# New beats for the loads and casts of `y`, and a new order of the work, in a two-layer graph attention kernel

**Profile.** How to read it: one execution, slowest core, us unless ns; L and a number is a source line. 1 busy time by engine, 2 the same in 40 slices (tenths; PEclk the granted TensorE clock), 3 DMA queues, 4 the chain that set the end, 5 groups by cost and what they waited for, 6 DMA issues and landing times.

```text
span 120.1 us, 3497 instructions; the slowest of 8 cores (117.0 to 120.1 us)
## 1 busy us (share of the span) xinstructions
PE 108.9 (91%) x1052; PEld 91.7 (76%) x1052; DVE 102.4 (85%) x291; ACT 94.4 (79%) x242; POOL 51.3 (43%) x60
## 2 busy tenths in 40 slices
PE   4978989999998998969998993999999999999990
PEld 3655443789997997959997983997998796767980
DVE  0599999999999956789989938776999999899972
ACT  1747899999999999968999999875799992775000
POOL 5065453363841480602505199691093399100000
PEclk9999999999999999999999999999999999999999
DMA  2799999999999998610242688869053008900002
GB/s 64 166 274 166 298 354 177 266 293 247 256 345 290 240 293 213 166 49 0 25 85 82 150 173 74 100 64 89 9 51 42 0 0 59 73 4 0 5 0 87
DMA packets 15381, 16.01 MB, mean 133 GB/s; under 512 B 2947, under 2 KB 13060, under 8 KB 15364
## 3 DMA queue, kind: packets, MB, share of 16 engines
q1 hardware_dynamic: 10800, 13.11, 40.3%
q0 software_dynamic: 4128, 2.36, 20.1%
q10 hardware_dynamic: 436, 0.33, 0.8%
HBM read 17.89 MB, written 0.26 MB: 151 GB/s over the span
## 4 chain that ended last, share of the span: by engine, by line
PE 49%; DMA 23%; ACT 9%; issue 6%; DVE 5%; SPq 4%; POOL 1%; DVEq 0%; ACTq 0%; POOLq 0%
DMA adj<-adjT 16%; PE O L485 7%; PE S L452 7%; PE S L454 6%; PE S L453 6%; PE O L490 6%; PE O L494 5%; PE O L492 5%; DMA keys<-yT 5%; PE S L442 5%; ACT wts L657 4%; SPq L323 3%; DMA x_res<-x_own 2%; ACT wts L671 2%; ACT rows L544 1%
## 5 line engine op out<-in xcount | busy, mean ns | idle before, releaser
L885 DVE TENSOR_TENSOR wts<-adj,wts 128x1024 f32<-128x1024 f32 x32 | 38.8, 1217 | 3.2 <-ACT wts L664 2.4
L485 PE MATMUL O<-rows,wts 128*128 128x129 f32 x240 | 29.2, 276 | 0.8 <-DVE wts L885 0.8
L452 PE MATMUL S<-q_T,keys 128*128 128x256 f16 (+1 forms) x96 | 27.9, 290 | 1.6 <-DMA keys<-yT 1.2
L485 PEld LDWEIGHTS O<-rows,wts 128*128 128x128 f32 x240 | 27.9, 191 | 1.7 <-issue 1.4
L664 ACT ACTIVATE wts<-S,key_scale 128x256 f32<-128x256 f32 (+1 forms) x52 | 23.3, 537 | 7.1 <-PE S L454 7.0
L454 PE MATMUL S<-q_T,keys 128*128 128x256 f16 (+1 forms) x96 | 27.9, 290 | 0.0
L453 PE MATMUL S<-q_T,keys 128*128 128x256 f16 (+1 forms) x96 | 27.9, 290 | 0.0
L490 PE MATMUL O<-vals,wts 128*128 128x129 f16 x136 | 23.9, 221 | 1.2 <-DVE wts_lo L892 1.2
L657 ACT ACTIVATE wts<-S,key_scale 128x256 f32<-128x256 f32 (+1 forms) x52 | 23.4, 549 | 0.6 <-PE S L442 0.6
L494 PE MATMUL O<-vals,wts_lo 128*128 128x129 f16 x136 | 23.9, 219 | 0.0
L492 PE MATMUL O<-vals,wts 128*128 128x128 f16 x136 | 23.9, 218 | 0.0
(11 more groups left out here) (104 smaller groups left out, 163.2 us busy)
## 6 DMA issues: line engine op xcount, KB each, us to landing
adj<-adjT SPq DMA_DIRECT2D x16, 512.0 KB, 15.2
rows<-y_keys SPq DMA_DIRECT2D x8, 256.0 KB, 4.9
rows<-x_keys SPq DMA_DIRECT2D x7, 256.0 KB, 6.1
keys<-yT POOLq DMA_DIRECT2D x14, 128.0 KB, 6.1
y_T<-yT SPq DMA_DIRECT2D x2, 256.0 KB, 14.4
vals<-y_keys POOLq DMA_DIRECT2D x4, 128.0 KB, 5.2
out<-x_res ACTq DMA_DIRECT2D x2, 128.0 KB, 1.8
x_res<-x_own SPq DMA_DIRECT2D x1, 192.0 KB, 2.8
```

The source lines that it names most:

```text
L452: nc.tensor.matmul(o, k[:, 0, :], q[:, 0, :], start=True, stop=False)
L485: last = nc.tensor.matmul(o, wts[i % SLOTS][:, c], rows[:, t0 + j, 0:D + 1], start=first and j == 0 and u % HALF == 0, stop=final and j == ...
L885: nc.vector.tensor_tensor(w, adj[:, t0:t0 + n, u0 * P:(u0 + un) * P], w, ALU.mult).then_inc(wts_ready, 1)
```

**Old kernel.**

| what | value |
|---|---|
| median of 3 runs (lowest, highest) | 123.96 us (121.47, 190.5) |
| the profiled execution: its time, its span | 121.96 us, 120.1 us |
| spans of the 8 cores | 117.0 to 120.1 us |
| granted TensorE clock of the cores | 0.997 to 1.000 |
| busy: TensorE matmul, VectorE, ScalarE, GpSimd | 108.9, 102.4, 94.4, 51.3 us |
| busy share of the DMA engines, from 10 to 40 us, from 40 to 50, from 50 to 60 | 0.99 to 1.01, 0.92, 0.14 |
| issue of a cast by GpSimd (`cast_yT`), median | 0.60 us |
| from the issue of an adjacency piece to its landing, median | 15.2 us |
| last adjacency piece asked for, its landing by the chain | 32.5 us, 51.3 us |

**Computes.**

```python
def _L0_gnn_ref(x, A_shape, W, bias, b):        # layer 0
    y = jnp.linalg.norm(x, axis=-1, keepdims=True)
    A = x @ x.T / (y @ y.T)
    A = jnp.tanh(A * b / 8.0) * 8.0
    A = jnp.exp(A) * A_shape                    # A_shape is adj, 4096 x 4096
    A = A / jnp.sum(A, axis=-1, keepdims=True)
    return (A @ x) @ W.T + bias

def _L1_gnn_ref(x, y, adj):                     # layer 1
    cos = _l2norm(x) @ _l2norm(y).T
    P = jax.nn.softmax(cos + (1.0 - adj) * -1e10, axis=-1)
    return 0.5 * (P @ y) + 0.5 * x

h = jnp.maximum(_layernorm(x, axis=-1), 0.0)    # x is 4096 x 128
x = x + _L0_gnn_ref(h, adj, W, bias, b)
h = jnp.maximum(_layernorm(x, axis=-1), 0.0)
x = x + _L1_gnn_ref(h, y, adj)                  # y is 4096 x 128
```

**Patch.** Only the tables of beats change; every function, tile and transfer is what it was. What changes in the order around the loads:

- SyncE: `yT` of group 0 goes from before the last three adjacency pieces to behind all of them, `y` of group 0 from behind 11 pieces to behind 10, and `yT` of group 1 from before `w` and `y` of group 3 to behind both. `y` of group 1 now comes behind `yT` of group 0.
- GpSimd: the first cast of `yT` comes behind `inv_x` of group 4, not of group 1; the casts of groups 2 and 3 come before `inv_x` of groups 6 and 7, that of group 4 before `inv_y` of group 0. `add_yT` of group 2 comes before `len_1(0)`. `len_1(1)` comes behind the casts of group 7, both `cast_yv` and `add_yT` of group 5; `rstd_1` of both halves comes behind it.
- ScalarE: `negate_yT` of group 2 comes right behind `copy_att_T(0)` and no longer behind `split_q1(0)`.
- TensorE: the products of steps 0 and 1 come before the scores of step 4, and the products of step 11 come behind the scores of step 15.

```diff
--- before.py
+++ after.py
@@ -50,86 +50,86 @@
...
 TENSOR_AT = dict(
-    warm=[-48, -28, 8, 8],
...
-    turn_att=[110, 138],
-    project=[117, 141],
-    turn_q1=[127, 156],
-    products=[38, 44, 48, 52, 59, 69, 74, 81, 92, 100, 102, 117, 122, 124, 127, 133, 146, 154, 174, 184, 201,
-        202, 209, 214, 214, 224, 241, 263, 264, 272, 291, 300],
+    warm=[-54, -39, -13, -4],
...
+    turn_att=[112, 137],
+    project=[116, 138],
+    turn_q1=[125, 159],
+    products=[25, 28, 43, 48, 54, 59, 75, 87, 96, 106, 107, 123, 123, 124, 125, 128, 158, 158, 171, 182, 194,
+        206, 213, 220, 228, 242, 255, 268, 269, 270, 270, 277],
 )
...
 SCALAR_AT = dict(
-    negate_yT=[None, None, 125, 125, 134, 150, 174, 187],
-    negate_yv=[None, None, None, None, None, None, 184, 209],
...
-    exps=[8, 17, 38, 40, 43, 44, 59, 60, 74, 77, 82, 93, 98, 112, 112, 121, None, None, None, None, None, None,
+    negate_yT=[None, None, 110, 122, 126, 140, 166, 166],
+    negate_yv=[None, None, None, None, None, None, 176, 185],
...
+    exps=[8, 8, 28, 29, 43, 47, 51, 61, 75, 87, 94, 96, 99, 118, 118, 120, None, None, None, None, None, None,
         None, None, None, None, None, None, None, None, None, None],
...
-    split_yv=[86, 89, 125, 133, 146, 205, None, None],
-    square_y=[None, None, 124, 125, 136, 186, 198, 200],
-    copy_att=[97, 131],
-    copy_att_T=[100, 133],
-    split_q1=[124, 159],
...
+    split_yv=[67, 108, 127, 127, 132, 189, None, None],
+    square_y=[None, None, 122, 125, 139, 149, 183, 199],
+    copy_att=[105, 131],
+    copy_att_T=[109, 135],
+    split_q1=[124, 157],
...
 )
...
 VECTOR_AT = dict(
...
-    low_yT=[61, 88, None, None, None, None, None, None],
-    low_yv=[84, 84, 124, 128, 141, 223, None, None],
...
-    sum_y=[44, 84, None, None, None, None, None, None],
-    max_y=[64, 87, 121, 128, 141, 178, 186, 202],
-    low=[None, None, None, None, None, None, None, None, None, 75, 81, None, None, None, 112, 122, None, None,
-        150, 159, 174, 176, 179, 185, 199, 208, 209, 227, 238, 238, 240, None],
...
-    max_1=[107, 137],
-    make_q1=[119, 141],
-    low_q1=[120, 144],
-    half_1=[144, 289],
...
+    low_yT=[93, 123, None, None, None, None, None, None],
+    low_yv=[58, 96, 124, 124, 129, 222, None, None],
...
+    sum_y=[66, 90, None, None, None, None, None, None],
+    max_y=[83, 103, 122, 123, 139, 151, 190, 199],
+    low=[None, None, None, None, None, None, None, None, None, 79, 86, None, None, None, 119, 122, None, None,
+        146, 157, 161, 179, 179, 197, 213, 223, 223, 223, 233, 241, 241, None],
...
+    max_1=[109, 141],
+    make_q1=[119, 142],
+    low_q1=[121, 145],
+    half_1=[174, 266],
...
 )
...
 POOL_AT = dict(
-    add_yT=[None, None, 99, 133, 167, 213, 226, 262],
-    add_yv=[None, None, None, None, None, None, 291, 299],
-    cast_yT=[-34, 22, 44, 57, 84, 141, 141, 212],
-    cast_yv=[None, None, None, None, None, None, 173, 233],
...
-    inv_x=[-69, -35, -28, -7, -7, 15, 24, 50],
-    inv_y=[58, 64, 122, 174, 188, 240, 240, 298],
-    rstd_1=[137, 238],
-    len_1=[86, 180],
+    add_yT=[None, None, 73, 144, 144, 260, 276, 297],
+    add_yv=[None, None, None, None, None, None, 299, 300],
+    cast_yT=[4, 20, 27, 30, 65, 103, 159, 177],
+    cast_yv=[None, None, None, None, None, None, 204, 243],
...
+    inv_x=[-61, -28, -27, -19, -3, 6, 38, 42],
+    inv_y=[65, 76, 148, 189, 272, 290, 297, 298],
+    rstd_1=[272, 272],
+    len_1=[75, 269],
 )
...
 DMA_AT = dict(
-    x=[None, -70, -69, -69, -69, -68, -45, -21],
-    adj=[-63, -35, -21, -21, -21, -21, -12, 35, 35, 35, 39, 44, 46, 116, 116, 116],
-    w=[166],
-    y=[40, 122, 127, 183, 225, 247, 257, 258],
-    yT=[76, 146, None, None, None, None, None, None],
+    x=[None, -69, -69, -69, -69, -59, -39, 45],
+    adj=[-55, -40, -40, 23, 34, 51, 51, 51, 72, 111, 125, 139, 139, 140, 140, 141],
+    w=[193],
+    y=[122, 186, 209, 209, 263, 269, 275, 276],
+    yT=[150, 261, None, None, None, None, None, None],
 )
...
```

More of the change, by code:

```diff
@@ L52 @@
 TENSOR_AT = dict(
-    warm=[-48, -28, 8, 8],
-    turn_keys=[None, 15, 15, 31, 45, 55, 69, 71],
-    turn_att=[110, 138],
-    project=[117, 141],
-    turn_q1=[127, 156],
-    products=[38, 44, 48, 52, 59, 69, 74, 81, 92, 100, 102, 117, 122, 124, 127, 133, 146, 154, 174, 184, 201,
-        202, 209, 214, 214, 224, 241, 263, 264, 272, 291, 300],
+    warm=[-54, -39, -13, -4],
+    turn_keys=[None, 0, 10, 18, 41, 54, 60, 65],
+    turn_att=[112, 137],
+    project=[116, 138],
+    turn_q1=[125, 159],
@@ L69 @@
-    split_q0=[-16],
-    copy_keys=[None, 5, 13, 24, 43, 47, 60, 67],
-    exps=[8, 17, 38, 40, 43, 44, 59, 60, 74, 77, 82, 93, 98, 112, 112, 121, None, None, None, None, None, None,
+    negate_yT=[None, None, 110, 122, 126, 140, 166, 166],
+    negate_yv=[None, None, None, None, None, None, 176, 185],
+    square_x=[None, None, None, 29, 30, 48, None, None],
+    rectify_x=[None, None, 5, None, None, None, None, None],
+    split_x=[None, None, None, None, None, None, 50, 54],
+    copy_q0=[-48],
@@ L72 @@
+    split_q0=[-1],
+    copy_keys=[None, 4, 11, 13, 40, 48, 56, 64],
+    exps=[8, 8, 28, 29, 43, 47, 51, 61, 75, 87, 94, 96, 99, 118, 118, 120, None, None, None, None, None, None,
         None, None, None, None, None, None, None, None, None, None],
     split_yT=[None, None, None, None, None, None, None, None],
-    split_yv=[86, 89, 125, 133, 146, 205, None, None],
-    square_y=[None, None, 124, 125, 136, 186, 198, 200],
-    copy_att=[97, 131],
-    copy_att_T=[100, 133],
-    split_q1=[124, 159],
@@ L79 @@
-    values_0=[-25],
+    split_yv=[67, 108, 127, 127, 132, 189, None, None],
[3 more added lines that the diff above has]
+    split_q1=[124, 157],
+    values_0=[-26],
 )
 VECTOR_AT = dict(
-    low_keys=[None, None, -7, 7, 31, 33, None, None],
-    low_yT=[61, 88, None, None, None, None, None, None],
-    low_yv=[84, 84, 124, 128, 141, 223, None, None],
-    low_q0=[-27],
-    stats_x=[None, -69, -43, -42, -28, -10, 2, 15],
-    mean_x=[None, -62, -38, -36, -21, 0, 6, 17],
@@ L98 @@
[L98 to L102, removed]
-    max_1=[107, 137],
-    make_q1=[119, 141],
-    low_q1=[120, 144],
-    half_1=[144, 289],
[L107 to L112, removed]
+    low_keys=[None, None, 10, 20, 33, 41, None, None],
+    low_yT=[93, 123, None, None, None, None, None, None],
+    low_yv=[58, 96, 124, 124, 129, 222, None, None],
@@ new lines @@
+    low_q0=[-19],
+    stats_x=[None, -68, -60, -57, -50, -47, 15, 23],
+    mean_x=[None, -61, -56, -56, -45, -38, 17, 25],
+    var_x=[-70, -60, -51, -49, -37, 7, 22, 33],
+    norm_x=[None, -51, -50, -4, 11, 26, 36, 41],
+    square_x=[None, -34, 1, None, None, None, 48, 52],
+    low_x=[None, None, None, None, None, None, 46, 46],
+    scale_x=[-56, -2, 16, 25, 40, 49, 54, 54],
+    sum_y=[66, 90, None, None, None, None, None, None],
+    max_y=[83, 103, 122, 123, 139, 151, 190, 199],
+    low=[None, None, None, None, None, None, None, None, None, 79, 86, None, None, None, 119, 122, None, None,
+        146, 157, 161, 179, 179, 197, 213, 223, 223, 223, 233, 241, 241, None],
@@ L113 @@
+    sum_1=[93, 128],
+    residual=[97, 130],
+    stats_1=[97, 134],
+    mean_1=[99, 135],
+    square_1=[103, 140],
+    max_1=[109, 141],
+    make_q1=[119, 142],
+    low_q1=[121, 145],
+    half_1=[174, 266],
+    base_1=[267, 269],
+    centre_1=[99, 137],
+    var_1=[103, 136],
+    make_q0=[-64],
+    take_b=[-65],
+    take_bias=[-1],
 )
 POOL_AT = dict(
-    add_yT=[None, None, 99, 133, 167, 213, 226, 262],
-    add_yv=[None, None, None, None, None, None, 291, 299],
-    cast_yT=[-34, 22, 44, 57, 84, 141, 141, 212],
@@ L119 @@
-    cast_yv=[None, None, None, None, None, None, 173, 233],
-    rstd_x=[-64, -52, -42, -37, -27, -9, 3, 10],
-    inv_x=[-69, -35, -28, -7, -7, 15, 24, 50],
-    inv_y=[58, 64, 122, 174, 188, 240, 240, 298],
-    rstd_1=[137, 238],
-    len_1=[86, 180],
+    add_yT=[None, None, 73, 144, 144, 260, 276, 297],
+    add_yv=[None, None, None, None, None, None, 299, 300],
+    cast_yT=[4, 20, 27, 30, 65, 103, 159, 177],
+    cast_yv=[None, None, None, None, None, None, 204, 243],
+    rstd_x=[-59, -59, -58, -31, -29, -26, -25, 6],
```

**Predicted.** TensorE was taken to bound the kernel, so only its gaps could be won or widened. The terms -0.9 - 1.1 + 0.6 + 0.4 gave -1.0 us, from 121.5 to 122.0 down to about 120.7 us, range 118.2 to 123.6.

**After the run.** The kernel now needs 0.81% more time.

The changed kernel took 122.78 us in the median of 20 runs (121.61 to 123.4), the kernel before 122.31 us beside it. The ratio is 1.0081 with a 95% interval of 1.0054 to 1.0107: a small slowdown, clear of noise, where a gain of 1 us was forecast. The ratio is larger than that of the two medians, 1.004, because it leaves out slow executions, those over 1.5% above the fastest of the same kernel: 7 of the 20 of the kernel before and none of the changed one. The profiled execution took 123.35 us.

A forecast was written before the change was run, and what follows sets the result against it.

The forecast's parts named there:

- three gaps of TensorE: TensorE's waits near the change: 0.9 us off at the adjacency, 1.1 us off at layer 1's start; losses 0.6 and 0.4 us.
- The adjacency wait: Layer 0, last adjacency piece: VectorE waits 0.9 us, products behind it 1.2 us; 256 KB less ahead takes 0.9 us off.
- The second gap: Start of layer 1: scores wait 1.2 us for group 2's low keys; the earlier negation takes 1.1 us off.
- The two losses of the sum: y of group 3 behind step 11's products, 0.6 us on; GpSimd's three more issues ahead of second-half query lengths, 0.4 us on.
- The range: Whole kernel: the forecast time of 120.7 us lies from 118.2 to 123.6 us.
- within 2%: Whole kernel: the time stays within 2% of the kernel before; chance 0.56.
- The strongest way to the other side: 2.6 us and 1.8 us paid in full, gains only half, VectorE still ahead of layer 1's masks: about 125 us.

**Why the prediction was wrong.**

The prediction summed three gaps of TensorE, near the adjacency, at the start of layer 1 and around the queries, and came to 1.0 us less. The kernel became slower, by a ratio of 1.0081 (1.0054 to 1.0107); the medians are 122.78 and 122.31 us. It was wrong in direction, and the true time lies inside its range.

**The step that failed: the new order of layer 0 got no term in the sum.** The prediction took it that only TensorE's listed gaps can be won or widened, since TensorE does the same work as before. But TensorE was without slack only together with two others. From 20 to 52 us of the undisturbed core of before, TensorE was busy for 31.4 of 32 us, VectorE for 30.4 and ScalarE for 31.9 (in the row: TensorE, its weight loads, VectorE, ScalarE, GpSimd):

```profile
20.00:52.00 32.00, 31.37 (x290) 28.88 (x291) 30.44 (x99) 31.91 (x74) 14.76 (x14) 1.00 0.88 250
```

There a step set back in one engine's order can hold the other two. On an undisturbed core, one that waits for no transfer of the adjacency or of y, mask 10 (VectorE's product of the weights of step 10 with the adjacency) starts at 51.73 us instead of 48.83, layer 1 at 67.69 instead of 65.53, and the core ends at 118.8 instead of 117.0 us. **This is the main cause: the new order of the work in layer 0 takes back on every core what the cores that waited for the adjacency gain.** That it is the order and not the loads is shown by two runs. With the new order and the loads and casts of before, the two cores that were held up least by loads (VectorE waited 1.1 and 0.5 us for y) started mask 10 at 51.69 and 51.74 us and layer 1 at 67.83 and 67.86 us, as in the changed kernel. With the loads alone moved in the kernel before, the fastest core ended at 116.9 to 118.1 us.

Which part of the order costs it is open. One part is that the exps of steps 9 and 10, the last two steps of the first half of the queries, stand behind one more tanh each on ScalarE, and their products, the copy and the transposes of the attention behind them. With this part alone brought into the kernel before, the fastest core went from about 117.1 to 118.8 us, so it can cause a loss of this size; but there two splits of y stood ahead of these exps as well. In the changed kernel the exp of step 8 was already 1.6 us late, and with this part put back mask 10 still started at 51.07 us and the fastest core rose to 119.9 us. The two negations of keys ahead of the queries, and the waits for the norms on ScalarE, were each put back or taken away without bringing the queries forward.

**The adjacency wait went, but the moved loads alone don't take it away, and it was worth nothing.** The prediction took 0.9 us off for it, by 256 KB less ahead of the last piece. With the loads alone moved in the kernel before, VectorE still waited 1.2 to 2.9 us for the adjacency on all eight cores; with the order alone, no core waited for it. Two things act. The last piece lands earlier: in the median of the eight cores at 51.1 us before, 51.0 with the loads alone moved, 48.7 with the order alone and 46.1 in the changed kernel (43.4 to 52.2, before 45.4 to 52.0). SyncE, held ahead of the last pieces by the load of y of group 0, asks for that load at 24.4 to 25.7 us and not at 26.7 to 28.5; with the order alone it does so at 24.4 to 25.3 us too. That within the order it is the earlier products of step 1 that release this load is argued from the traces and not tried. On the slowest core of the changed kernel the last piece was asked for at 30.2 us and took 17.9 us, so it landed at 48.1 (before: asked for at 32.5, landed at 51.3):

```profile
L323 SPq DMA_DIRECT2D adj<-adjT x1: 1326/1326/1326, 30.2 to 30.2; - x1
DMA to landing us min/median/max: 17.9/17.9/17.9
```

And the order starts mask 10 2.9 us later. Six of eight cores had waited before, and the slowest started layer 1 at 67.72 us; the undisturbed core of after starts it at 67.69 us. The order is now as late on every core as the adjacency had made the worst ones. Nor is the wait gone for good: in the execution with the transposes of the attention moved one place, three cores of this order waited 0.5 to 1.9 us for the adjacency.

**The second gap did not go, it moved from step 18 to step 19 and grew.** The prediction took 1.1 us off for the scores that wait for the low keys of group 2. Those were indeed ready. But the adding transfer of group 3, issued at 68.0 us on the slowest core, now comes among six loads of y and yT that SyncE asks for from 63.4 to 68.9 us; before there were five, from 60.9 to 67.7 us, and this adding transfer was issued behind them, at 70.2 us. In the changed kernel the slowest of the three adding transfers of that stretch took 6.4 to 9.0 us to land on the eight cores, before 4.3 to 6.8 us, and on two cores step 19 waited 1.3 and 1.5 us. The core with the 1.5 us was the slowest of the execution; of the rest of its 2.6 us above the best core it had lost 0.9 us before its first mask. With y of groups 5 to 7 held until this transfer had landed, the adding transfers took at most 5.5 us, no core waited for one, and the ratio fell from 1.0081 to 0.9996 (0.9956 to 1.0037), while the fastest core stayed at 118.8 us or above. This is the second cause. The Trainium skill, page "DMA: Bandwidth & Descriptors", section "Queues, rings and completion order", says that each DMA engine goes round the queue rows that have work for it, a packet from each in turn. The runs agree in that loads on SyncE's queue slowed a transfer on GpSimd's, 9.0 us against at most 5.5 without three of them; the turns themselves no run here shows.

**The two losses of the sum were mis-sized.** It put 0.6 us on for y of group 3 behind the products of step 11, taking the score step ahead of them for 2.6 us. A step of twelve matmuls of 256 columns takes 1.3 us (one every 0.109 us; 0.217 us is that of 512 columns), and no engine waited for that load on any core. It put 0.4 us on for GpSimd's longer list ahead of the second half's lengths; there GpSimd waited 0.6 us for VectorE in the changed kernel, so it was not late, and nothing shows a loss.

**The range held, and so did "within 2%", in part by luck**: a loss that had no term in the sum stood against gains of about its size. The strongest way to the other side, both these losses in full, 125 us, was named with the right sign and the wrong cause.

**What to carry to other kernels.**

Where three engines are all busy for over 95% of a stretch, price every move in any engine's order there by what is set behind it, not by the waits that the slowest core shows: take the start of the same mask or score step on the fastest and on the slowest core, before and after. A run whose time is spoilt by a late wait can still answer for all that came before that wait. With many cores ask of a wait that is to go on which cores it ends: here it ended on six of eight, and a later order laid the same delay on all. And a load put off does not vanish; see which transfer it will meet, above all a small one that something waits for.

**What the runs showed of the hardware.**

An adding transfer of one key group, issued by GpSimd, landed in anything from 3.4 to 9.0 us within the changed kernel; held apart from three loads of SyncE it took at most 5.5 us in that stretch. The 8 cores run the same program, but they start their first mask at different times: in the changed kernel between 18.75 and 19.66 us on the six undisturbed cores, and a core that started 0.9 us late and waited for no transfer was 0.9 us late at mask 31 too (112.00 against 111.12 us).
